# Second attention on fp32r tiles split on chip, two heads in 64-row groups

**Profiler page.** The page is one execution under the profiler, slowest core; times in us unless marked ns, Lnnn a source line. Parts: engine busy times, 40 slices in busy tenths (PEclk is TensorE's granted clock), DMA queues, the critical chain, the costliest instruction groups (busy, mean ns, idle before and its releaser), DMA issues.

```text
span 631.7 us, 9303 instructions
## 1 busy us (share of the span) xinstructions
PE 543.2 (86%) x3532; PEld 268.9 (43%) x3532; DVE 387.8 (61%) x719; ACT 356.2 (56%) x705; POOL 38.6 (6%) x47
## 2 busy tenths in 40 slices
PE   5889988988979570999999999999998997667997
PEld 2655664555424100222222322222474483553886
DVE  2455654255647490788888887820645645866986
ACT  2677777486443300368767777788755624405553
POOL 5000000020012100100000000001200000000000
PEclk9999999699899655599999999999998998869999
DMA  8600000000007988000340000000000000000000
GB/s 291 262 2 2 1 3 2 0 3 1 0 22 144 121 174 217 0 2 1 47 56 1 2 1 2 2 1 2 0 2 1 1 1 2 1 0 1 0 34 34
DMA packets 8277, 22.65 MB, mean 36 GB/s; under 512 B 1699, under 2 KB 5027, under 8 KB 7075
## 3 DMA queue, kind: packets, MB, share of 16 engines
q1 hardware_dynamic: 8232, 22.06, 15.1%
HBM read 17.80 MB, written 4.19 MB: 35 GB/s over the span
## 4 chain that ended last, share of the span: by engine, by line
PE 69%; ACT 12%; DVE 6%; DMA 6%; SPq 3%; issue 2%; POOL 0%; ACTq 0%
PE ps L392 62%; PE ps L570 6%; DMA scr<-r_o 3%; SPq L445 3%; ACT r_p L1062 2%; DMA r_stk<-mt 2%; ACT r_p L1054 2%; DVE mx L1426 2%; ACT r_p L1026 1%; ACT r_p L1028 1%; ACT r_p L1165 1%; DVE r_p L1500 1%; DVE r_prt L1494 1%; DMA xt<-in_xT 1%; DVE r_prt L1504 1%
## 5 line engine op out<-in xcount | busy, mean ns | idle before, releaser
L392 PE MATMUL ps<-r_stk 98*128 98x512 bf16 (+3 forms) x768 | 163.2, 413 | 29.3 <-DMA r_stk<-mt 15.9
L1165 ACT ACTIVATE r_p<-ps 128x512 f32<-128x512 f32 x256 | 132.5, 626 | 91.0 <-PE ps L392 90.2
L1426 DVE TENSOR_REDUCE mx<-ps 128x1 f32<-128x1024 f32 x128 | 151.0, 1220 | 50.4 <-PE ps L392 50.2
L392 PEld LDWEIGHTS ps<-r_stk 98*128 98x128 bf16 (+2 forms) x768 | 53.3, 129 | 160.8 <-issue 42.4
L392 PE MATMUL ps<-r_p,r_v 128*32 128x512 f32 (+3 forms) x832 | 81.1, 483 | 0.9 <-ACT r_p L1165 0.9
L1351 DVE CUSTOM_DVE_ANT_0 r_p<-ps,r_tab 128x209 f32<-128x209 f32 (+1 forms) x128 | 44.9, 401 | 34.7 <-PE ps L392 34.7
L1054 ACT ACTIVATE r_p<-r_p,mx 128x209 f32<-128x209 f32 (+1 forms) x128 | 57.8, 483 | 3.0 <-DVE mx L1351 2.9
L1062 ACT ACTIVATE r_p<-ps 95x512 f32<-95x512 f32 (+2 forms) x48 | 28.5, 593 | 37.7 <-PE ps L570 37.7
L570 PE MATMUL ps<-cst,r_p 128*95 128x128 f32 (+2 forms) x320 | 46.6, 288 | 2.0 <-ACT r_p L1054 1.1
L570 PEld LDWEIGHTS ps<-cst,r_p 128*95 128x95 f32 (+2 forms) x320 | 37.6, 155 | 19.7 <-ACT r_p L1054 9.5
L1359 DVE COPY r_p<-ps 95x512 f32<-95x512 f32 (+1 forms) x32 | 22.0, 686 | 25.8 <-PE ps L570 25.8
(11 more groups left out here) (185 smaller groups left out, 673.0 us busy)
## 6 DMA issues: line engine op xcount, KB each, us to landing
r_stk<-scr SPq DMA_DIRECT2D x48, 128.0 KB, 8.3
r_tab<-in_tab SPq DMA_DIRECT2D x4, 836.0 KB, 14.0
r_tab<-in_w SPq DMA_DIRECT2D x1, 2688.0 KB, 16.3
scr<-r_prt SPq DMA_DIRECT2D x4, 384.0 KB, 3.0
scr<-r_o SPq DMA_DIRECT2D x4, 384.0 KB, 17.6
cst<-in_cst SPq DMA_DIRECT2D x1, 1124.5 KB, 18.3
r_tab<-in_tab SPq DMA_DIRECT2D x2, 532.0 KB, 7.5
r_tab<-in_tab SPq DMA_DIRECT2D x1, 1064.0 KB, 10.4
```

Of the source, the lines that this page charges most:

```text
L392: return nc.tensor.matmul(out, lhsT, rhs, start=start, stop=stop, **kw)
L1165: nc.scalar.activation(pa2[:, u % 12, :], ps[:, l2_bank(u), :], ACT.Exp).then_inc(sem("exp2"), 1)
L1426: v.tensor_reduce(mx[:, 4 * h + qt:4 * h + qt + 1], ps[:, bank:bank + 2, :], AXIS.XY, ALU.max)\
```

**Timings so far.**

| what | before |
| --- | --- |
| time, median of 2 runs | 633.91 us (630.59 to 637.24) |
| the profiled execution: time, span | 633.92 us, 631.7 us |
| PE busy | 543.2 us (86%) |
| DVE busy | 387.8 us (61%) |
| ACT busy | 356.2 us (56%) |
| POOL busy | 38.6 us (6%) |

**Reference program.**

```python
# layer 0's end, then layers 1 and 2
y = x + out * gate
x = (y - mu) / jnp.sqrt(var + 1e-05) * ln_g + ln_b
x = depthwise_conv3x3(x, kernel_without_its_centre) + x
q = _to_heads(_conv1x1(x, Wq, bq), 8)
k = _to_heads(_conv1x1(xp, Wk, bk), 8)      # xp: x padded by reflection, 38 x 38
v = _to_heads(_conv1x1(xp, Wv, bv), 8)
energy = jnp.einsum('bhdq,bhdk->bhqk', q, k)
attn = jax.nn.softmax(energy, axis=-1)
out = jnp.einsum('bhdk,bhqk->bhdq', v, attn)
x = gamma * out + x
```

**Modification.** q and k are projected with their weights laid out three times, so that a head has 48 rows and two heads stand in the rows from 0 and from 64 of one tile. A part of the rows is made the low part (the value less its fp32r rounding) and the rest the high part; the tiles are fp32r and are written on chip. The first pass takes, in one entry, 128 queries and 512 keys of both heads of a pair; DVE makes two maxima of it. The maxima of a step are put into a zeroed tile, turned on PE and added by DVE into rows 48 and 49 of the query tile. Of the projections only those of the first block stand ahead of the loop. The end of layer 0 for the second image, its convolution, its values and the other twelve projections are jobs in the loop, in an order that all engines share (`l2_order`); a job takes one of the two pairs of PSUM banks between which the first pass alternates. A convolution on DVE takes 1024 columns at a time instead of 512. The list of transfers loses the store of the parts, the loads of the stacks and those of the maxima; the weights of the last layer are loaded when the first attention's scores are done.

```diff
+L2_JOBS = {(0, 2): ("heads", 0), (0, 5): ("proj", 4), (0, 8): ("centre", 0), (0, 11): ("proj", 5), (0, 14): ("variance", 0),
+           (1, 0): ("proj", 6), (1, 3): ("proj", 7), (1, 8): ("conv", 0),
+           (2, 2): ("values", 1), (2, 4): ("proj", 8), (2, 8): ("proj", 9), (2, 12): ("proj", 10), (3, 2): ("proj", 11),
+           (4, 2): ("proj", 12), (4, 6): ("proj", 13), (4, 10): ("proj", 14), (4, 14): ("proj", 15)}
+def l2_order():
+    order = []
+    for n in range(2 * NB):
+        for r in range(16):
+            order.append(("first", n, r))
+            if n and r == 1:
+                order.append(("max", n - 1, 0))
+            if (n, r) in L2_JOBS:
+                kind, i = L2_JOBS[n, r]
+                order += [(kind, i, k) for k in range(len(PE_TAPS) if kind == "conv" else 1)]
+    order.append(("max", 2 * NB - 1, 0))
...
+    for n in range(2 * NB):
+        a = at["max", n, 0] + 1
+        b = at["max", n + 1, 0] + 1 if n + 1 < 2 * NB else a
+        before += [a + min((k + 1) * (b - a) // 28, b - a) for k in range(32)]
...
         def _(sp):
-            for t in range(NT):
-                store_parts(2, t)
-                if t % 2:
-                    image_stored(2, t // 2)
-                    load_stack(2, 2 * (t // 2))
-                    if t == 1:
-                        load_stack(2, 1)
+            sp.wait_ge(sem("tt0"), HG * NU)
             sp.dma_start(r_tab[:, 0:W3N], io["w3"]).then_inc(sem("in_w3"), 16)
-            for n in range(NB2):
-                b, qh = n // 2, n % 2
-                sp.wait_ge(sem("p1_taken2"), U2 * (n + 1))
-                for h in range(HG):
-                    sp.dma_start(stk[K1_L2:K1_L2 + 2, b % 3, 0, h, tile(qh)], mt[8 * h:8 * h + 8, :]).then_inc(sem("mrow2"), 16)
...
         def _(pe):
+            def project2(j, bank):
+                b, pr, a = j // 4, j // 2 % 2, 1 - j % 2
+                o = W2A[("wq2", "wk2")[a]][0] + C * (2 * (b % NG) + pr)
+                for t in range(2):
+                    last = mm(ps[:, bank + t, :], w2[:, o:o + C], x2[:, tile(2 * (b // NG) + t)])
+                last.then_inc(sem("pj2"), 1)
...
+            def l2_first(n, r, bank):
+                b, qh, pr, qt, kh = n // 2, n % 2, r // 8, r // 2 % 4, r % 2
...
+                q0 = qh * TILE + 128 * qt
+                for e in range(2):
+                    rows = slice(64 * e, 64 * e + PARTS)
+                    last = mm(ps[:, bank + e, :], stkr[rows, b % 3, 0, pr, q0:q0 + 128], stkr[rows, b % 3, 1, pr, tile(kh)])
+                last.then_inc(sem("s1_2"), 1)
+            def l2_turn(n, bank):
+                pe.wait_ge(sem("zmax"), n + 1)
+                for pr in range(2):
+                    for qt in range(4):
+                        o = C * (4 * pr + qt)
+                        last = nc.tensor.transpose(ps[:, bank + pr, C * qt:C * (qt + 1)], zmax[:, o:o + C], ident)
+                last.then_inc(sem("s1_2"), 1)
+            def l2_entry(e):
+                kind, i, k = order[e]
+                bank = 2 * (slot[e] % 2)
+                if not (kind == "conv" and k):
+                    slot_free(slot[e])
...
             def l2_second(u):
-                mm(ps[:, l2_bank(u), :], stk[0:K2_L2, b % 3, 1, h, 128 * c:128 * c + 128],
-                   stk[0:K2_L2, b % 3, 0, h, tile(qh)]).then_inc(sem("s2_2"), 1)
+                pr, rows = h // 2, slice(64 * (h % 2), 64 * (h % 2) + PARTS + 2)
+                mm(ps[:, l2_bank(u), :], stkr[rows, b % 3, 1, pr, 128 * c:128 * c + 128],
+                   stkr[rows, b % 3, 0, pr, tile(qh)]).then_inc(sem("s2_2"), 1)
...
+            for u in range(32 * NB2):
+                while issued < before[u]:
+                    l2_entry(issued)
+                    issued += 1
+                l2_second(u)
+                if u % 4 == 3 and u > 4:
+                    l2_values(u // 4 - 1)
...
         def _(act):
+                if kind == "proj":
...
+                    nc.scalar.activation(xb[:, i % 2, :].rearrange("p (b n) -> p b n", b=2), ps[:, bank:bank + 2, :], ACT.Identity,
+                                         bias=vv(f"b{'qk'[a]}2_{2 * (b % NG) + pr}")).then_inc(sem("xb"), 1)
...
         def _(dve):
+                if kind == "first":
+                    dve.wait_ge(sem("s1_2"), taken[e])
+                    o = 32 * (i % 2) + 16 * (k % 2) + 2 * (k // 2)
+                    v.tensor_reduce(mx[:, o:o + 2], ps[:, bank:bank + 2, :], AXIS.X, ALU.max).then_inc(sem("p1"), 1)
+                    if k == 15:
+                        maxima(i)
+                elif kind == "max":
+                    b, qh = i // 2, i % 2
+                    dve.wait_ge(sem("s1_2"), taken[e])
+                    v.tensor_tensor(stkr[:, b % 3, 0, :, tile(qh)], ps[:, bank:bank + 2, :], stkr[:, b % 3, 0, :, tile(qh)].bitcast(F32), ALU.add).then_inc(sem("p1"), 1)
...
         def _(pool):
+                elif kind == "proj":
...
+                    g.tensor_scalar(lowr[:, :], xb[:, i % 2, :], vv(("ls_q", "ls_k")[a]), None, ALU.mult).then_inc(sem("low2p"), 1)
+                    pool.wait_ge(sem("low2p"), i - 3)
+                    g.tensor_tensor(stkr[:, b % 3, a, pr, :], xb[:, i % 2, :], lowr[:, :].bitcast(F32), ALU.subtract).then_inc(sem("sp2p"), 1)
```

More of the change, by code:

```diff
@@ L186 @@
 W0E = 5 * C
-W2 = [("wq2", C), ("wk2", C), ("wv2", C)]
+W2 = [("wq2", NPAIR * C), ("wk2", NPAIR * C), ("wv2", C)]
+VI = NCH * VB + HD
+L2_JOBS = {(0, 2): ("heads", 0), (0, 5): ("proj", 4), (0, 8): ("centre", 0), (0, 11): ("proj", 5), (0, 14): ("variance", 0),
[13 more added lines that the diff above has]
+    order.append(("max", 2 * NB - 1, 0))
+    slot, done, at, c, p = [], [], {}, -1, 0
+    for kind, i, k in order:
+        c += not (kind == "conv" and k)
+        p += kind in ("first", "max")
+        slot.append(c)
+        done.append(p)
+        at[kind, i, k] = len(slot) - 1
+    before = []
+    for n in range(2 * NB):
+        a = at["max", n, 0] + 1
+        b = at["max", n + 1, 0] + 1 if n + 1 < 2 * NB else a
+        before += [a + min((k + 1) * (b - a) // 28, b - a) for k in range(32)]
+    return order, slot, done, at, before
 W3 = [("wq3", C), ("wk3", C), ("wv3", C), ("wo3", C), ("lkg", C), ("lkb", C), ("aw1", 2048), ("aw2", 512),
@@ L701, in _, with tap @@
             pe.wait_ge(sem("kd"), 9)
[L702 to L714, removed]
+            def tap(t, k, bank):
+                i = PE_TAPS[k]
+                r0 = 16 * (t % 2) + i // 3
+                return mm(ps[:, bank, :], kd[:, i, :], pad[:, t // 2, r0:r0 + 16, i % 3:i % 3 + W], start=k == 0, stop=k == conv_end)
@@ L730, in _ @@
[L730 to L750, removed]
[L751 to L756 removed]
+            pe.wait_ge(sem("lnout"), 2)
@@ new lines, in _, with slot_free @@
+            for t in range(2):
+                for k in range(len(PE_TAPS)):
+                    last = tap(t, k, t)
+                last.then_inc(sem("conv"), 1)
+            pe.wait_ge(sem("in_w2"), 16)
+            pe.wait_ge(sem("x2_ready"), 2)
+            for j in range(4):
+                if j > 1:
+                    pe.wait_ge(sem("lnd"), (0, 0, 6, 8)[j])
+                project2(j, (2, 0, 4, 6)[j])
+            pe.wait_ge(sem("sp2"), 1)
+            values_2(0, 2)
+            def slot_free(c):
+                if c == 0:
+                    pe.wait_ge(sem("sp2"), 2)
+                elif c == 1:
+                    pe.wait_ge(sem("vev2"), 1)
+                else:
+                    e = slot.index(c - 2)
+                    kind, i, k = order[e]
+                    if kind in ("first", "max"):
+                        pe.wait_ge(sem("p1"), taken[e])
+                    elif kind == "proj":
+                        pe.wait_ge(sem("xb"), i - 3)
+                    elif kind == "heads":
+                        pe.wait_ge(sem("yg"), 4)
+                    elif kind == "centre":
+                        pe.wait_ge(sem("cenb"), 4)
+                    elif kind == "variance":
+                        pe.wait_ge(sem("lv"), 4)
+                    elif kind == "conv":
+                        pe.wait_ge(sem("x2_ready"), 4)
+                    elif kind == "values":
+                        pe.wait_ge(sem("vev2"), 2)
@@ new lines, in l2_turn @@
+            def l2_turn(n, bank):
[6 more added lines that the diff above has]
+            def l2_entry(e):
+                kind, i, k = order[e]
+                bank = 2 * (slot[e] % 2)
+                if not (kind == "conv" and k):
+                    slot_free(slot[e])
+                if kind == "first":
+                    l2_first(i, k, bank)
+                elif kind == "max":
+                    l2_turn(i, bank)
+                elif kind == "proj":
+                    if i % 4 == 0:
+                        pe.wait_ge(sem("x2_ready"), 2 * (i // 8) + 2)
+                    project2(i, bank)
+                elif kind == "heads":
+                    pe.wait_ge(sem("og0"), 8)
+                    for t in range(2, 4):
```

(194 more changed lines are left out.)

278 lines of the change are left out of this document (110 added, 168 removed).

**After the run.** Change in run time: +4.2%.

The kernel became slower: 659.38 us in the median of 11 runs (656.89 to 668.70) against 634.26 us (628.57 to 639.34, 10 runs). The ratio is 1.0424, 95% interval 1.0374 to 1.0475; it compares only the fast runs of both, without those that were over 1.5% longer than the fastest run of the same kernel. The profiled execution has a span of 657.5 us, against 631.7 us before: 25.8 us more.

What follows compares the result with a forecast made beforehand. The prediction took the second attention's start and its loop's pace to set the time. With 32 us off the start and the loop 14 us longer (43 against 29), 634 - 32 + 14 = 616 us, between 597 and 640.

Steps and rivals of the forecast that it cites:

- the jobs: In the second attention's loop: some 21 would hold a pair of banks, losing 0.9 us each, 19 us; image two's tail about 10 us.
- the pace: In the second attention's loop: overlapping heads relieve PE, reductions set the time, 29 us less; eight additions of maxima cost 14 us.
- The start: Before the second attention's loop: two transfers of 18.48 and 13.69 us leave the chain of waits, 32 us won.
- with little put back: Before the loop: taking 32 us off the chain would return little of it, as the first pass can start earlier too.
- The rival that was named for the slower end: In the loop: heads don't overlap, PE keeps its pace plus jobs' matmuls, some 45 us against 32 won, 647 us; chance slower 0.14.

**Why the prediction was wrong.**

616 us were forecast, 597 to 640, and 659.38 us were measured. The main cause is the work that was put into the loop as jobs (twelve projections, and the second image's tail: its end of layer 0, its convolution and its values). It was not hidden there. With all jobs left out, the loop from its first reduction to its last exponential took 224.4 us instead of 282.2, and the kernel 604.98 us. The loop had been forecast 14 us longer than before and became 58.6 us longer (282.2 against 223.6). Of the 44.6 us between the two, 28.8 lie in the jobs, forecast as 29 us and measured as 57.8, and 15.8 in the pace without them, forecast as 15 us won and measured as 0.8 lost.

1. The start was forecast as 32 us won, 18.48 and 13.69 us of two transfers that leave the chain. The number came out (the first reduction came at 183.0 us instead of 214.9), but in part by luck: before the change the wait for the maxima, from 237.74 us on, stood behind the first reduction and held up the second pass, whose first exponential came 27.5 us earlier (224.6 instead of 252.1). And as built here, taking the transfers away did not bring the start forward by itself. With the second image's tail put back ahead of the loop and no transfer there, the first reduction came at 221.8 us, later than before the change, when the parts still went through DRAM. The earlier start was bought by moving the tail, and the tail had to be paid in the loop: the claim "with little put back" did not hold.

2. The jobs were forecast as 19 us of stalls, 21 jobs at 0.9 us each, and 10 us of DVE for the tail (the list of jobs has seventeen entries). This is the main step that failed. Measured are 57.8 us. With the projections alone left out, the loop became 30.9 us shorter, which leaves 26.9 for the tail; with the tail alone moved ahead of the loop, it became 33.3 us shorter, which leaves 24.5 for the projections. The forecast counted what a job does to DVE and to the pair of banks, and not what it asks of PE, whose products are made in the order in which they are issued. A projection is four passes over 512 columns, and in a step at full clock (one eighth of the loop) it cost 2.3 us (34.1 us with four, 25.0 without), though DVE does nothing for it. Most of that is PE's own time: from 300 to 400 us the twenty passes of five projections kept PE busy for 9.9 us, 2.0 for each:

```profile
L425 PE MATMUL ps<-x,w 128*128 128x512 f32 x20 | 9.9, 618 | 0.9 <-DVE mx L1334 0.9
```

With the products of the projections made twice, that step grew by 1.7 us more for each. The forecast also missed that the change makes this work larger: the layout with three copies gives q and k 512 rows each instead of 128, and the records with the group's names rise from 18 before to 66 after:

```profile
L392 PE MATMUL ps<-x,w 128*128 128x512 f32 x18 | 10.2, 703 | 4.2 <-DVE pad L1296 3.1 <-ACT x L1090 1.0
```

```profile
L425 PE MATMUL ps<-x,w 128*128 128x512 f32 x66 | 34.8, 659 | 5.8 <-DVE mx L1334 3.8 <-ACT x L1111 1.0 <-DVE x L1391 0.9
```

The copy out of the banks, 1.12 us on ACT, follows the products in the chain. In the step with four projections PE waited 0.5 us for it in all, so the handing over of the banks is the smaller part. The split on POOL (2.85 and 2.38 us for each projection) is long but does not stand in the chain.

3. The pace was forecast as 29 us won, because PE would be relieved and reductions alone would set it once two heads overlap, and 14 us lost for the additions of the maxima. The heads did overlap: two products of 0.50 us each took 0.50 us together. But PE was not relieved. In a step without jobs it was busy 22.3 us, where it had been busy 23.07: the first pass took 8.4 us of it instead of 9.6, and the turning of the maxima 1.1 us. The step took 25.0 us, where it had taken 23.3. Of the difference 1.6 us came from the order of issue, which leaves the last four exponentials of a step without a product of the first pass: with no jobs and the first pass spread over all of the step, it took 23.4 us. There PE is busy 21.9 us and DVE, with reductions and additions, 20.5 us; what keeps the step above both is not shown. The Trainium skill says in "TensorEngine Tiling (Array Packing)", section PSUM Bottleneck, that tiling speeds up TensorE but not the emptying of PSUM. The trace agrees in that a reduction takes 1218 ns after and 1220 ns before, and that ACT's exponential did not change either.

4. The rival that was named for the slower end was that the heads do not overlap, PE keeps its pace and gets the jobs' products besides (647 us). Its condition was false, as the heads overlap, but what it feared came: PE stayed nearly as busy in a step and got the jobs' products besides, at a higher price than the rival's 45 us (57.8 us for the jobs).

What stays open: how the tail's 27 to 33 us divide into its own parts; why pairs that overlap relieve PE by so little in a full step (the weight load of one product took 185 ns, where it had taken 97, but no run tests whether that is the reason); and how much of the cost of the jobs is the half clock described below, since jobs and clock could not be set apart in steps 1 to 3.

**What to carry to other kernels.**

Moving work from ahead of a loop into it gains only what the loop's engines have free at that point in their order: here the loop hid 5.5 us of the 38.8 that the second image's tail took ahead of it. Ask for each job on which engine it runs and what stands behind it there. PE, 85% busy over the span, passed 1.7 us of added products on to the step at full length, though the average shows room. When operands are laid out in copies to save passes in the loop, count the work that makes the copies; here the products with the projections' names rose from 18 to 66, and the twelve projections in the loop cost 24.5 to 30.9 us. And when two products are to overlap, count what the engine's busy time of a whole step becomes, with the work that the new layout adds: here it went from 23.07 to 22.3 us.

**What the runs showed of the hardware.**

- The clock of TensorE fell inside the loop. That is not new with the change: before, the stretch from 220 to 260 us, with the loop's first steps in it, was granted 0.50 throughout. After, in step 1, the four passes of a projection took 3.38 us; in step 5 they took 1.99 us. The stretch from 206.7 to 220.3 us was granted 0.77 of the full clock on average (its first 3.4 us, with the four passes, 0.57) and step 5 all of it:

```profile
206.70:220.30 13.60, 11.12 (x22) 3.96 (x22) 7.61 (x9) 3.29 (x3) 5.18 (x2) 0.77 0.00 0
```

```profile
343.33 1.99 PE L425 MATMUL ps<-x,w 128*128 128x512 f32 x4
```

In step 1 the second pass has not begun, and PE waits for DVE's reductions between its products. The Trainium skill, "TensorE: Matmul & The Clock Gate", section What's actually happening, gives two levels, 1.2 and 2.4 GHz; the trace agrees: in step 1 the last two weight loads of the four passes begin 0.85 us apart (207.76 and 208.61 us), and at full clock two neighbouring ones begin 0.43 us apart (212.51 and 212.94 us in the kernel with the tail ahead of the loop).

- More work on PE cost little where the clock was higher with it: with the products of the projections made twice, step 1 was granted 0.91 instead of 0.81 of the clock and grew by 0.3 us, where two projections at full clock would have added 3.4 (1.7 each, as in step 5). Step 3 went the same way: 1.00 instead of 0.87, and 0.9 us more for three projections. Step 2 was granted 0.86 instead of 0.92 and grew by 5.6 us for two. These are two single profiles; why the clock differed is not shown. The first step in the changed kernel, and in the one with doubled products:

```profile
183.00:219.00 36.00, 26.08 (x57) 9.49 (x58) 21.63 (x22) 5.79 (x6) 14.62 (x6) 0.81 0.00 0
```

```profile
182.20:218.50 36.30, 26.32 (x65) 10.12 (x66) 21.69 (x23) 5.84 (x6) 14.65 (x6) 0.91 0.00 0
```

- Two products on the row groups from 0 and from 64, into different banks, took 0.50 us together and 498 ns each, fp32r and 512 columns, at a granted clock of 1.00. In a full step the gain was small: 32 such products kept PE busy for 8.4 us, where 32 of 96 rows had taken 9.6 without overlap.
